# New places for the steps of two attention stages, and causal score maxima masked head by head on VectorE

### Which function is being tuned?

```python
x = x + attn0(layernorm(x))          # a0: 16 heads of 16, window of 128, rotary
x = x + experts(layernorm(x))        # 8 experts, top 2
x = x + attn1(layernorm(x))          # a1: 16 heads of 16, causal, xpos rotary
x = x + ternary(x)

scores = einsum('bhqd,bhkd->bhqk', q, k) / sqrt(DH * NUM_HEADS)
scores = where(tril(ones((s, s))), scores, -inf)
weights = softmax(scores)
inter = einsum('bhqk,bhkd->bhqd', weights, v)
out = inter @ Wo.T + bo
```

### What does the change do?

All times of the tables are new. `PV` steps had a place by group (`main`), shared with `T`; now each has its own name (`PV` + group + key block). In the causal stage `whole` is False for every bank: no mask matmul follows `S`, and VectorE runs one masked maximum for each head.

```diff
 PLACES = {
     "a1": {
-        "main0": (-0.0096, 0.3088), "sums0": (0.2051, 0.00113), "flip0": (0.3292, 0.01622), "scale0": (0.4066, 0.00171),
+        "main0": (-0.0095, 0.3088), "sums0": (0.2423, 0.00085), "flip0": (0.3194, 0.01617), "scale0": (0.4334, 0.00042),
...
-        "main3": (0.8173, 0.15832), "sums3": (0.952, 0.00642), "flip3": (0.0364, 0.00269), "scale3": (0.0297, 0.00168),
-        "S0": (0.0488, 0.01816), "S1": (0.2664, 0.01816), "S2": (0.5212, 0.02136), "S3": (0.7574, 0.01882),
+        "main3": (0.806, 0.09883), "sums3": (0.9759, 0.00087), "flip3": (0.0361, 0.00207), "scale3": (0.0278, 0.00304),
+        "S0": (0.0575, 0.01816), "S1": (0.267, 0.01816), "S2": (0.5163, 0.02136), "S3": (0.7805, 0.02448),
...
-        "minus1": (0.1158, 0.06305), "back": (0.08, 0.00566), "out": (0.13, 0.0072), "add": (0.1262, 0.00613),
+        "store1": (0.8374, 0.01086), "minus1": (0.1399, 0.011), "back": (0.0673, 0.02234), "out": (0.1194, 0.00166),
...
+        "PV00": (0.0723, 0.00302), "PV01": (0.2038, 0.00455), "PV02": (0.2087, 0.00103), "PV03": (0.2083, 0.00767),
+        "PV10": (0.3301, 0.02867), "PV11": (0.4889, 0.00235), "PV12": (0.5253, 0.00527), "PV13": (0.5343, 0.00012),
...
     },
 }
...
                 for g, steps in enumerate(main_steps(i)):
                     for k, step in steps:
-                        put(i, "main" + str(g), step, k)
+                        put(i, "main" + str(g) if step[0] == "T" else "PV" + str(g) + str(step[3]), step, k)
...
@@ VectorE, step S
-                    whole = not window and per > 1
+                    whole = False
                     if whole:
                         last = nc.vector.tensor_reduce(nmax[:, qb, g * HG + h:g * HG + h + per],
...
```

More of the change, by code:

```diff
@@ L123 @@
     "a0": {
[8 rows of a table removed]
[L132 to L140, removed]
[8 rows of a table added]
+        "minus1": (0.1997, 0.01356), "back": (-0.0022, 0.02752), "out": (0.1578, 0.00048), "add": (0.1895, 0.00293),
@@ new lines @@
+        "stats2": (0.2315, 0.00378), "aggr2": (0.2185, 0.03844), "norm2": (0.359, 0.0277), "y": (0.1546, 0.00223),
+        "turn2": (0.4958, 0.00398), "score": (0.7667, 0.15576), "exp2": (0.7866, 0.07318), "place": (0.8283, 0.0002),
+        "gates": (0.7327, 0.01211), "spots": (0.9191, 0.01518), "scatter": (-0.1089, 0.00086), "fetch0": (0.1529, 0.004),
+        "high0": (0.323, 0.00102), "rest0": (0.1622, 0.03216), "keep0": (0.3377, 0.00946), "fetch1": (0.7243, 0.00024),
+        "high1": (0.9252, 0.00341), "rest1": (0.5117, 0.00425), "keep1": (0.9674, 0.00043), "v": (-0.0862, 0.26627),
@@ L141 @@
+        "vcopy": (0.0004, 0.0034), "minus0": (0.6265, 0.0282), "load": (0.5567, 0.00517), "aggr": (0.5592, 0.00361),
+        "stats": (0.7065, 0.00016), "norm": (0.0887, 0.00591), "turn": (0.2145, 0.00014), "stack": (0.8814, 0.00414),
[5 rows of a table added]
     },
     "a1": {
[8 rows of a table removed]
-        "minus1": (0.1158, 0.06305), "back": (0.08, 0.00566), "out": (0.13, 0.0072), "add": (0.1262, 0.00613),
-        "stats2": (0.1994, 0.00694), "aggr2": (0.2785, 0.00232), "norm2": (0.2747, 0.01033), "y": (0.3071, 0.02303),
-        "turn2": (0.3648, 0.00979), "last": (0.4473, 0.00021), "final": (0.4285, 0.01229), "v": (0.024, 0.04954),
@@ L154 @@
[L154 to L157, removed]
[13 rows of a table added]
+        "mix1": (1.0113, 0.00077), "stats": (1.0124, 0.00742), "shift": (0.373, 0.00842), "norm": (0.0994, 0.00649),
@@ L158 @@
+        "turn": (0.1603, 0.00663), "stack": (1.0918, 0.00799), "bias": (-0.7708, 0.00305), "quantise": (0.3999, 0.00153),
[4 rows of a table added]
     },
@@ L162 @@
         -3: {
-            "aggr": (1.171, 0.0006), "load": (0.2981, 0.00286), "stats": (0.8323, 0.00114),
+            "aggr": (0.8212, 0.00022), "load": (0.686, 0.00068), "stats": (0.7731, 0.00229),
         },
         -2: {
-            "aggr": (0.9066, 0.046), "load": (0.279, 0.00027), "norm": (0.1156, 0.00048), "part00": (0.3407, 0.00602),
[4 rows of a table removed]
+            "aggr": (0.3649, 0.00731), "load": (0.3483, 0.0073), "norm": (-0.2083, 0.02077), "part00": (0.2914, 0.02356),
[4 rows of a table added]
         },
         -1: {
-            "S0": (0.0608, 0.03247), "S1": (0.3145, 0.02054), "S2": (0.4473, 0.02834), "S3": (0.705, 0.04448),
@@ L174 @@
-            "aggr": (0.7979, 0.00606), "load": (0.1255, 0.00146), "minus0": (0.5697, 0.11957), "norm": (-0.1178, 0.00068),
[4 rows of a table removed]
-        },
[11 rows of a table removed]
-            "turn": (0.1612, 0.01384), "v": (-0.0908, 0.00563), "vcopy": (-0.0302, 0.00281),
+            "S0": (0.0415, 0.02258), "S1": (0.3459, 0.01924), "S2": (0.4686, 0.04177), "S3": (0.8074, 0.04062),
+            "aggr": (0.5499, 0.00307), "load": (0.2792, 0.0019), "minus0": (0.6226, 0.05247), "norm": (-0.3236, 0.00148),
[4 rows of a table added]
+            "vcopy": (-0.4225, 0.00816),
+        },
[16 rows of a table added]
+            "turn": (0.2248, 0.00062), "v": (0.0994, 0.01856), "vcopy": (-0.0141, 0.00028),
@@ L192 @@
         },
         14: {
[6 rows of a table removed]
-            "scatter": (-0.1384, 0.07479), "score": (0.6167, 0.00106), "spots": (1.0864, 0.0185), "stats2": (0.2165, 0.00036),
-            "sums0": (0.1606, 0.00504), "sums1": (0.4637, 0.00121), "sums2": (0.6752, 0.00019), "sums3": (0.9906, 0.00027),
-            "turn2": (0.5008, 0.00189), "v": (-0.0597, 0.00065), "vcopy": (-0.0911, 0.01181), "y": (0.281, 0.0029),
[10 rows of a table added]
+            "scatter": (0.0303, 0.0174), "score": (0.6267, 0.018), "spots": (1.017, 0.04774), "stats2": (0.2204, 0.00068),
@@ L203 @@
+            "sums0": (0.1313, 0.00264), "sums1": (0.4646, 0.00716), "sums2": (0.7687, 0.00015), "sums3": (0.9483, 0.01062),
+            "turn2": (0.5484, 0.00089), "v": (0.2321, 0.25692), "vcopy": (0.238, 0.00553), "y": (0.0193, 0.00753),
         },
         15: {
[5 rows of a table removed]
-            "scale3": (0.0038, 0.00983), "scatter": (-0.145, 0.05983), "score": (0.5372, 0.06551), "spots": (0.8147, 0.03197),
-            "stats2": (0.2257, 0.00174), "sums0": (0.1384, 0.001), "sums1": (0.4657, 0.00071), "sums2": (0.739, 0.00183),
@@ L212 @@
-            "sums3": (1.0763, 0.01296), "turn2": (0.4941, 0.00683), "y": (0.3169, 0.02491),
[9 rows of a table added]
+            "scale3": (-0.0088, 0.01961), "scatter": (0.1139, 0.00055), "score": (0.5718, 0.0024), "spots": (0.7162, 0.00301),
+            "stats2": (0.1785, 0.00612), "sums0": (0.1467, 0.00548), "sums1": (0.4878, 0.01799), "sums2": (0.7791, 0.00066),
+            "sums3": (0.8312, 0.00458), "turn2": (0.4886, 0.00155), "y": (0.2899, 0.00026),
         },
         16: {
-            "aggr2": (0.2414, 0.01348), "back": (0.092, 0.00997), "exp2": (0.8619, 0.01974), "flip3": (-0.1491, 0.01027),
@@ L216 @@
-            "gates": (0.5719, 0.00557), "norm2": (0.2405, 0.00361), "pads": (-0.3637, 0.01151), "scale3": (0.1594, 0.00104),
-            "scatter": (0.6182, 0.01096), "score": (0.6254, 0.00901), "spots": (1.1048, 0.00947), "stats2": (0.2537, 0.006),
-            "turn2": (0.5346, 0.02141), "y": (0.1423, 0.03986),
+            "add": (0.2141, 0.02057), "aggr2": (0.6156, 0.00885), "back": (-0.0191, 0.03101), "exp2": (0.7948, 0.09757),
+            "flip3": (-0.1415, 0.00037), "gates": (0.7365, 0.0002), "norm2": (0.2823, 0.05193), "out": (0.2816, 0.00141),
@@ L219 @@
+            "pads": (-0.0527, 0.00335), "place": (0.9731, 0.0127), "scale3": (-0.0415, 0.08007), "scatter": (0.7782, 0.00974),
+            "score": (0.7526, 0.15576), "spots": (0.8903, 0.00115), "turn2": (0.5816, 0.00699), "y": (0.2528, 0.00103),
         },
         17: {
-            "scatter": (-0.1414, 0.03602),
+            "scatter": (0.1528, 0.00024),
         },
@@ L225 @@
         -3: {
-            "aggr": (1.0165, 0.0222), "gather0": (-0.143, 0.01872), "gather1": (0.606, 0.00508), "load": (0.5618, 0.00971),
-            "mix0": (0.8189, 0.01405), "mix1": (0.8968, 0.03635), "stats": (0.9486, 0.02424),
+            "aggr": (0.9334, 0.03555), "gather0": (0.2132, 0.00137), "gather1": (0.5558, 0.00128), "load": (0.3022, 0.04298),
+            "mix0": (0.3551, 0.01421), "mix1": (0.4593, 0.00715), "stats": (0.7556, 0.00481),
         },
         -2: {
[6 rows of a table removed]
[6 rows of a table added]
         },
         -1: {
[7 rows of a table removed]
-            "vcopy": (0.0928, 0.00075),
-        },
[12 rows of a table removed]
[8 rows of a table added]
+        },
[16 rows of a table added]
         },
         14: {
-            "S0": (0.0007, 0.01282), "S1": (0.2406, 0.02179), "S2": (0.5066, 0.02563), "S3": (0.765, 0.02258),
-            "add": (0.1936, 0.01335), "aggr2": (0.2722, 0.00205), "back": (0.1002, 0.01432), "final": (0.4319, 0.01116),
[6 rows of a table removed]
[11 rows of a table added]
         },
         15: {
[5 rows of a table removed]
[10 rows of a table added]
         },
         16: {
```

(24 more changed lines are left out.)

### What did one profiled run look like?

How to read it: one execution, slowest core, us unless ns; L and a number is a source line. 1 busy time by engine, 2 the same in 40 slices (tenths; PEclk the granted TensorE clock), 3 DMA queues, 4 the chain that set the end, 5 groups by cost and what they waited for, 6 DMA issues and landing times. The chain is left out here.

```text
span 2712.2 us, 50761 instructions
## 1 busy us (share of the span) xinstructions
PE 2406.1 (89%) x17551; PEld 1655.8 (61%) x17722; DVE 1752.9 (65%) x5775; ACT 1354.6 (50%) x2419; POOL 900.5 (33%) x847
## 2 busy tenths in 40 slices
PE   4899999999999489999999946898999999999996
PEld 2465566556665379889888833455555555555553
DVE  4777877887786454444454426777777777777761
ACT  2465666656665233333333312465566665665564
POOL 1446545654652300000000033444444444444300
PEclk8899999999999789999999966899999999999998
DMA  4676776677643577877787634455444444454420
GB/s 149 196 221 209 226 213 213 215 226 224 199 151 101 200 259 274 287 276 280 262 285 247 236 123 139 142 151 144 126 133 126 125 126 129 139 147 127 132 56 16
DMA packets 259616, 490.19 MB, mean 181 GB/s; under 512 B 25608, under 2 KB 191112, under 8 KB 249416
## 3 DMA queue, kind: packets, MB, share of 16 engines
q1 hardware_dynamic: 241944, 435.23, 51.2%
q0 software_dynamic: 17456, 52.19, 5.7%
HBM read 299.65 MB, written 186.52 MB: 179 GB/s over the span
## 5 line engine op out<-in xcount | busy, mean ns | idle before, releaser
L900 ACT ACTIVATE a_pr<-a_bank 128x512 f32<-128x512 f32 (+1 forms) x1152 | 637.4, 574 | 387.0 <-PE a_bank L1323 254.6
L1184 DVE CUSTOM_DVE_ANT_0 a_junk<-a_bank,a_smask 128x256 bf16<-128x256 f32 (+3 forms) x1536 | 651.5, 463 | 131.8 <-PE a_bank L1420 126.7
L1464 PE MATMUL a_bank<-a_pr,a_va 128*32 128x256 f32 (+3 forms) x4096 | 349.2, 417 | 22.0 <-ACT a_pr L900 14.4
L1781 PE MATMUL e_bank<-e_xh,e_under 128*128 128x512 f32 (+1 forms) x1248 | 361.4, 375 | 1.4 <-DVE e_xl L1757 1.4
L1420 PE MATMUL a_bank<-a_kst,a_qst 96*128 96x128 bf16 (+3 forms) x1024 | 266.0, 314 | 30.7 <-DVE a_nmax L1184 12.8
L1323 PE MATMUL a_bank<-a_mask,a_identb 128*128 128x128 bf16 (+2 forms) x981 | 279.8, 285 | 0.0
L1446 PE MATMUL a_bank<-a_qst,a_kst 98*128 98x512 bf16 (+3 forms) x1024 | 253.8, 305 | 12.2 <-ACT a_pr L900 10.7
L1781 PEld LDWEIGHTS e_bank<-e_xh,e_under 128*128 128x128 f32 x1248 | 222.2, 189 | 40.7 <-DVE e_xl L1757 1.8
L1781 PE MATMUL e_bank<-e_xl,e_under 128*128 128x512 f32 (+1 forms) x624 | 233.1, 374 | 0.0
L1668 POOL DMA_DIRECT2D results_dram<-e_yt x39 | 29.3, 753 | 612.6 <-DVE e_yt L1736 595.1
L1691 ACT ACTIVATE e_sa<-e_bank,e_b 128x512 f32<-128x512 f32 (+1 forms) x156 | 101.5, 651 | 247.3 <-PE e_bank L1781 225.6
(11 more groups left out here) (214 smaller groups left out, 5004.9 us busy)
## 6 DMA issues: line engine op xcount, KB each, us to landing
e_under<-ws_dram SPq DMA_DIRECT2D x39, 2048.0 KB, 9.0
a_parts_dram<-a_parts SPq DMA_DIRECT2D x224, 256.0 KB, 3.1
e_under<-ws_dram SPq DMA_DIRECT2D x39, 1024.0 KB, 6.0
e_under<-a_parts_dram SPq DMA_DIRECT2D x96, 384.0 KB, 6.7
a_kst<-a_parts_dram SPq DMA_DIRECT2D x96, 384.0 KB, 9.8
a_parts_dram<-a_parts SPq DMA_DIRECT2D x32, 768.0 KB, 5.9
ws_dram<-a_ws SPq DMA_DIRECT2D x24, 1024.0 KB
a_qst<-a_parts_dram SPq DMA_DIRECT2D x64, 384.0 KB, 8.9
```

The lines of the kernel that those rows point to most:

```text
L900: nc.scalar.activation(pr[b][:, h:h + per, :], TB_[at % 2][:, 0:per * w].rearrange("p (h w) -> p h w", h=per), ACT.Exp, scale=scale).then_ ...
L1184: last = nc.vector.tensor_tensor_reduce(junk[:, at % 2, j * w:(j + 1) * w], SB_[at % 2][:, j * w:(j + 1) * w], smask[:, T - w:T], scale=-1 ...
L1464: last = nc.tensor.matmul(PVB[32 * j:32 * (j + 1), q0:q0 + w], va[i % 2][:, b, (g * HG + j) * VW:(g * HG + j) * VW + 32], pr[b][:, j, :], ...
L1781: last = nc.tensor.matmul(out[:, 0:s.columns], first(s.slot, low)[:, kc, col:col + P], x[s.slot][:, kc, 0:s.columns], start=(p == 0), stop ...
```

### How long did it take before?

| | |
|---|---|
| measured time, median of 3 | 2713.08 us |
| the profiled execution's own time | 2714.14 us |
| span in its trace | 2712.2 us |
| TensorE busy | 2406.1 us (89%) |
| VectorE busy | 1752.9 us (65%) |
| ScalarE busy | 1354.6 us (50%) |
| GpSimd busy | 900.5 us (33%) |
| a0, 100 to 950 us: TensorE, VectorE busy | 756.86, 636.16 us |
| experts, 1060 to 1650 us: TensorE, VectorE busy | 539.34, 279.26 us |

### What did the forecast say?

The prediction took TensorE to set the pace in the second attention stage, with VectorE staying below it. It summed 2713 - 30 (masks) + 8 (VectorE's queue) - 18 (places) = 2673 us, range 2635 to 2715 us.

### Did it help?

Run time went down by 3.1%.

The changed kernel takes 2630.18 us (median, 2624.28 to 2634.29), beside 2713.35 us (2712.34 to 2715.16) for the kernel before: a ratio of 0.9691 [0.9672, 0.9711]. The profiled execution took 2634.29 us, its span is 2632.6 us.

What follows compares the result with a forecast made beforehand.

Steps and rivals of the forecast that it cites:

- TensorE sets the pace of the causal stage: Second attention stage, 1790 to 2640 us: TensorE busy 794 of 850 us, VectorE 617; TensorE waits mostly for `back` transposes, 35.4 us.
- The masks leave TensorE: Second attention stage: removing 192 mask matmuls, 61 us at most, 24 us by columns, takes an estimated 30 us off TensorE's path.
- VectorE's longer queue: Second attention stage: VectorE gains 91 us of work, a 128-column step holds its bank 1.47 instead of 0.69 us; 8 us back.
- The new places of both attention stages: Every step of both attention stages moves; together 18 us less, the least certain term.
- only part of the wait of the `back` transposes goes: Second attention stage: scaling stays just ahead of `back`, so only part of that 35.4 us wait (12 waits) was expected to go.
- Both stages gain by their places: Both attention stages: the moved steps were credited with 18 us less for the two together.
- The mask term: Second attention stage: 30 us less on TensorE for the removed mask matmuls, 8 us taken back for VectorE's longer queue.
- The way to the slower side that was priced: Score banks and `back` delayed, half of VectorE's 91 us on TensorE, order saves nothing: 2729 us; slower by over 0.2%: 0.13.

### Why the direction was right and the size too small

The main cause of the measured 83 us (2713.35 to 2630.18 us) is the new order of the causal stage, not the masks. With the new places alone, masks as before, the kernel took 2633.57 us, 80 us less; with the mask change alone it took 2720.09 us, 0.31% more. The causal stage shrank by 85.7 us (1091.9 to 1006.2), the experts' stretch by 6.6 (all of it in TensorE's wait ahead of the first causal matmul, 36.21 to 29.11 us), and the first attention stage grew by 12.7. In the causal stage the order took away a wait of VectorE for gathered rows that TensorE had to sit out, the lower clock behind it, and part of the scores' wait for their maxima. Point by point:

1. *TensorE sets the pace of the causal stage.* Right. Over the same 12 of the 16 sequences it was busy for 705.2 of 756.0 us before and 659.1 of 683.3 us after, and VectorE, at 84% after, never overtook it. But that TensorE waits there for mostly one thing, 35.4 us of `back` waits, held for its matmuls alone: its weight loads waited 80.9 us for the score maxima in these sequences, and the prediction didn't look at them. (The 56 idle us that it read from 1790 to 2640 us are a few us too many: 53 matmul records are missing there.)

2. *The masks leave TensorE (30 us less), VectorE's longer queue takes 8 us back.* This term failed: -22 us was forecast, and some +8 (1.0031 [1.0014, 1.0048]) was measured at the old places and -3 (2633.57 to 2630.18 us) at the new ones, the latter not clear of zero. The saving was near: in the timeline before, a 512-column mask matmul holds up the next matmul by 0.22 us (starts at 1892.45 and 1892.67 us), and by that the 65,536 columns are worth an estimated 28 us. The price was too small, although VectorE got less work than forecast: 25.0 us of busy time with the mask change alone (1752.9 to 1777.9) and 24.0 us at the new places, not 91. The prediction added up the lengths of instructions that overlap; a step of four 128-column heads held its bank for 0.93 us, not 1.47. But a score bank is free only once its maxima are taken, and the scores' weight loads came to wait longer for it by about as much: 105.3 instead of 80.9 us at the old places and 83.6 instead of 68.6 at the new ones, in 12 of the 16 sequences. An estimate for all 16 is 33 and 20 us, where 8 were forecast. These waits lie in part under running matmuls: in the 12 sequences, at equal clock, TensorE's busy time fell by 11.5 us (two traces of one order differ by some 4) and its idle time rose by 6.3; how the waits divide between the two is not shown. With the old places of the scores put back into the changed kernel, TensorE's own wait for the maxima doubled (19.1 to 37.3 us) and the kernel took 2654.09 us. So with the new masks some 24 us hang on the spacing of the scores. What this spacing brings with the masks as before, and what the products' own places and the new lags bring, was not tried.

3. *The new places of both attention stages: 18 us less, and only part of the wait of the `back` transposes goes.* This is the step that failed most: the places gave 80 us. The profile before had that wait as TensorE's largest, 35.4 us in 12, and the prediction stopped one step short of its cause. The scaling that released it took 0.42 us; what held it was the instruction in front of it on VectorE, a `mix` that waited for gathered rows. VectorE stood 57.0 us in 24 such waits in 12 sequences. These gathers were issued late, because an earlier `mix`, late in the order, still held their buffer. Moving that `mix` and the gather earlier in the kernel before, and nothing else, removed the `back` wait and brought the kernel to 2681.98 us (0.9905 [0.9877, 0.9933]), with 29.6 us off the 12 sequences, of the 67.4 that all new places took off them; moving the one `mix` late in the changed kernel brought the wait back (85.4 us in 12) and the kernel to 2751.30 us, slower than before. The new order has neither wait.

4. *No term for the clock.* The row that the prediction used for TensorE's load had a granted clock of 0.97 in it, and the sum passed over it. In the 12 sequences the clock's loss was up to (1 - 0.97) x 756 = 23 us before, and nothing after (1.00). The lower clock came with the `back` waits: before, it fell at ten of the twelve, and around one of 3.59 us it was 1.00 ahead and 0.50 in the 5 us behind. With one `mix` late in the changed kernel, and 7 us of `back` wait in each sequence, it was 0.93 over these sequences; without these waits, at the new places, 1.00. It isn't the `back` waits alone: with the gathers early in the old order it was still 0.98, and one fall there (to 0.57) began where the scores waited 0.93 and 0.53 us for their maxima. The Trainium skill, "TensorE: Matmul & The Clock Gate", section "HAM oscillation — how this bites in real kernels", has a wait in each round of a loop throttling the clock anew, and puts the loss at half of the throttled time. The trace agrees: before, the clock fell anew at ten of twelve such waits, to a half (0.50).

5. *Both stages gain by their places.* Wrong for the first one, and this hid part of the gain. There the new order let the transposes of the negated maxima wait for VectorE's scaling, 25.4 us in 12 waits, with sixteen eight-column matmuls behind each wait; the clock of these sequences fell from 0.98 to 0.93, up to 33 us more lost ((1 - 0.93) x 653.7 less (1 - 0.98) x 640.2). It isn't that the waits grew: the old order had 40.7 us of other, mostly shorter waits in these sequences, the new one 28.7 in all. By the timeline the scaling was late because a subtraction ahead of it on VectorE took 2.07 instead of 0.19 us beside a GpSimd instruction, with four masked maxima in between; no run took away the subtraction's delay alone. With the old order of that stage alone put back, the kernel took 2619.57 us. With the scaling earlier it took 2604.15 us, and with the eight-column matmuls moved ahead of the transposes as well 2585.53 us (0.9526 [0.9499, 0.9552]), the clock at 0.99. Whether the narrow matmuls count by themselves or only through the shorter waits that came with their move (2.3 us in 5) stays open: the last edit changed both.

In sum: forecast 2713 - 22 - 18 = 2673 us; measured, the masks -3 and the places -80, which gives 2630 us. The mask term was too hopeful by 19 us, the places too modest by 62. That the direction came out is in part luck: the masks, on which more than half of the forecast gain rested, brought next to nothing. The way to the slower side that was priced, that half of VectorE's 91 us lands on TensorE and the order saves nothing, was half true: VectorE got 25 us and not 91, and with the masks alone the kernel did become slower (2720.09 us), but the order saved 80.

### What carries over to other kernels?

When the pacing engine waits for a short instruction of another engine, look at what stood in front of that instruction in its own in-order queue; here a 0.42 us scaling stood behind a wait for gathered rows, and that in turn behind a late buffer release. Price such a wait together with the granted clock of its stretch: where the clock is below 1.00, removing the wait can give back both. Work moved from the pacing engine to one that releases its buffers isn't free just because that engine has idle time: it is paid where the buffers come free, and here a new spacing of the steps was worth 24 us. Instructions whose rows overlap are sized by the engine's busy time or from start to start, not by the sum of their lengths.

### What did the runs show of the hardware?

- A VectorE subtraction of 128x32 elements took 0.19 us, and 2.07 us when it ran beside GpSimd's 2.12 us subtraction of 128x1024 elements; the masked maxima of 128x256, which read a bank of the accumulator memory, took 420 ns on average beside such a GpSimd instruction (341 of them) and 418 ns without one (566). The Trainium skill, "SBUF — State Buffer", section "Who interferes with whom", says that a VectorE instruction with two SBUF inputs contends with a GpSimd instruction that reads SBUF. The trace agrees.
- Waits of at most 2.1 us, twelve in 654 us, each followed by sixteen eight-column matmuls, went with a clock of 0.93. Waits of up to 1.7 us, 59 of them in 708 us of the causal stage, went with 1.00. The sum of the waits (25.4 and 37.3 us) doesn't tell which of the two costs clock.
